# A Mamba and gated-MLP sandwich on 8 cores: all four channel chunks of the causal convolution on TensorE

**Profile.** The page is one execution under the profiler, slowest core; times in us unless marked ns, Lnnn a source line. Parts: engine busy times, 40 slices in busy tenths (PEclk is TensorE's granted clock), DMA queues, the critical chain, the costliest instruction groups (busy, mean ns, idle before and its releaser), DMA issues. The chain is left out here.

```text
span 1306.8 us, 10184 instructions; the slowest of 8 cores (1289.2 to 1306.8 us)
## 1 busy us (share of the span) xinstructions
PE 838.3 (64%) x3420; PEld 614.8 (47%) x3420; DVE 1096.4 (84%) x964; ACT 647.8 (50%) x1021; POOL 614.8 (47%) x167
## 2 busy tenths in 40 slices
PE   8437655784668646774479467764556325559996
PEld 6124344543455335543364355544431124548886
DVE  4898899899988899889998898889989899984312
ACT  4445743574337634574446544573467545321421
POOL 1085455644555446554565354644696366611000
PEclk9768777886778777876777566876577665658887
DMA  9860035101410033002410132002001800562000
GB/s 273 242 184 0 3 103 161 33 3 64 147 46 1 18 136 128 33 2 68 157 33 3 48 131 100 33 3 96 33 1 24 251 1 1 146 172 61 1 1 18
DMA packets 25798, 96.59 MB, mean 74 GB/s; under 512 B 5200, under 2 KB 11600, under 8 KB 18064
## 3 DMA queue, kind: packets, MB, share of 16 engines
q1 hardware_dynamic: 22080, 84.37, 20.4%
q0 software_dynamic: 3664, 11.53, 3.1%
HBM read 94.85 MB, written 1.05 MB: 73 GB/s over the span
## 5 line engine op out<-in xcount | busy, mean ns | idle before, releaser
L1011 POOL TENSOR_TENSOR hx<-dtu,b_all 128x2048 f32<-128x2048 f32 x128 | 581.6, 4546 | 507.0 <-DVE hx L924 366.3
L481 PE MATMUL bank<-ident,hx 128*128 128x128 f32 x1792 | 337.7, 369 | 296.8 <-DVE hx L924 296.8
L722 ACT ACTIVATE bank<-dt,aneg 128x512 f32<-128x512 f32 x512 | 338.2, 684 | 264.1 <-DVE hx L907 262.4
L481 PEld LDWEIGHTS bank<-ident,hx 128*128 128x128 f32 x1792 | 308.8, 196 | 335.9 <-DVE hx L924 326.2
L907 DVE TENSOR_TENSOR_SCAN hx<-bank,hlast,hx 128x512 f32<-128x512 f32 x256 | 309.0, 1263 | 28.9 <-ACT bank L722 28.9
L907 DVE TENSOR_TENSOR_SCAN hx<-bank,hx 128x512 f32<-128x512 f32 x256 | 294.1, 1203 | 40.5 <-ACT bank L722 40.4
L924 DVE TENSOR_TENSOR hx<-hx,c_all 128x2048 f32<-128x2048 f32 x112 | 260.1, 2322 | 6.4 <-DVE hlast L913 0.4
L420 PE MATMUL bank<-hnT,win 128*128 128x512 f32 x112 | 69.0, 756 | 50.2 <-ACT gate L651 35.8
L505 PE MATMUL bank<-wout,xi 128*128 128x256 f32 x224 | 63.6, 454 | 8.3 <-DVE xi L932 8.3
L420 PEld LDWEIGHTS bank<-hnT,win 128*128 128x128 f32 x112 | 26.4, 254 | 82.9 <-issue 33.8
L409 PE MATMUL bank<-hnT,win 128*128 128x512 f32 x128 | 61.6, 638 | 1.8 <-ACT hnT L606 1.8
(11 more groups left out here) (112 smaller groups left out, 939.6 us busy)
## 6 DMA issues: line engine op xcount, KB each, us to landing
b_all<-bc_rows SPq DMA_DIRECT2D x32, 1024.0 KB, 5.2
c_all<-bc_rows SPq DMA_DIRECT2D x28, 1024.0 KB, 5.9
h_True<-h_dram POOLq DMA_DIRECT2D x2, 4096.0 KB, 21.2
win<-w_in_dram SPq DMA_DIRECT2D x4, 1024.0 KB, 5.7
hx<-h_dram SPq DMA_DIRECT2D x4, 1024.0 KB, 11.0
w_True<-w_dram POOLq DMA_DIRECT2D x3, 1024.0 KB, 12.0
wout<-w_out_dram SPq DMA_DIRECT2D x4, 512.0 KB, 4.7
dt<-h_dram SPq DMA_DIRECT2D x2, 1024.0 KB, 9.3
```

The lines of the kernel that those rows point to most:

```text
L481: i = pe.matmul(ysum[c % 2][:, t * P:(t + 1) * P], buffer(u, k)[:, n, t * P:(t + 1) * P], ident[:], is_transpose=True, start=False, stop=( ...
L722: act.activation(slot[n][:], dt[u % 2][:, c, :], ACT.Exp, scale=aneg[:, col:col + 1]).then_inc(decay_made, 1)
L1011: pool.tensor_tensor(buffer(u, k)[:], dtu[u % 2][:, c:c + 1, :].to_broadcast([P, GROUP, TOK]), b_all[g][:], ALU.mult).then_inc(inject_made, 1)
```

**Timings so far.**

| what | before |
|---|---|
| time, median of 3 runs | 1314.5 us |
| the profiled execution: time / span of its slowest core | 1308.94 us / 1306.8 us |
| spans of the 8 cores | 1289.2 to 1306.8 us |
| VectorE (DVE) busy | 1096.4 us, 84% |
| TensorE (PE) busy | 838.3 us, 64% |
| ScalarE (ACT) busy | 647.8 us, 50% |
| GpSimd (POOL) busy | 614.8 us, 47% |
| mean granted TensorE clock of that core | 0.730 |

**Task.**

```python
def mamba_mixer(x, ipw, cw, cb, xpw, dtw, dtb, A_log, Dp, opw):   # 4 layers, D = 256, E = 512, 16 states
    xz = einsum('bld,ed->ble', x, ipw)
    xi, z = split(xz, 2, axis=-1)
    xc = causal depthwise convolution of xi, 4 taps per channel (cw)
    u = silu(xc + cb)
    xdb = einsum('ble,re->blr', u, xpw)
    dt_in, Bm, C = split(xdb, [16, 32], axis=-1)
    dt = softplus(einsum('blr,er->ble', dt_in, dtw) + dtb)
    h_t = exp(dt_t * A) * h_(t-1) + dt_t * u_t * B_t              # 16 states per channel
    y_t = sum over the states of h_t * C_t
    y = (y + u * Dp) * silu(z)
    return einsum('ble,de->bld', y, opw)
```

**Patch.** TensorE convolves chunks 0 to 3, VectorE none. The matrices of the diagonals double from 8 to 16 per layer. ScalarE evicts each chunk of the projection once (into the convolution's input) and each convolved chunk once. The tables get places for four convolutions; in a full stage the first two stand at one place. The waits for the buffer of `uu` move from the projection's eviction to that of the convolution. The scratch memory of dynamic DMA is set to 8192 bytes, since the diagonals take more of the on-chip memory.

```diff
-PE_CONV = (2, 3)
-DVE_CONV = (0, 1)
+PE_CONV = (0, 1, 2, 3)
 TENSOR_AT = {
-    "full": {... "x0": 3.5, "x2": 4, "conv0": 4.5, "conv1": 5, "xdb": 6.5, "dt": 7,
+    "full": {... "x0": 3.5, "x2": 4, "conv0": 4.5, "conv1": 4.5, "conv2": 5, "conv3": 5.5, "xdb": 6.5, "dt": 7,
-    "state": {... "x0": 5, "x2": 5.5, "conv0": 6.5, "conv1": 7, "xdb": 9.5, "dt": 10.5,
+    "state": {... "x0": 5, "x2": 5.5, "conv0": 6, "conv1": 6.5, "conv2": 7, "conv3": 7.5, "xdb": 9.5, "dt": 10.5,
 SCALAR_AT = {
-    "full": {... "y0": 4.5, "conv0": 5, "conv1": 5.5, "silu": 6, "xdb": 6.5, ...
+    "full": {... "y0": 4.5, "conv0": 5, "conv1": 5, "conv2": 5.5, "conv3": 6, "silu": 6, "xdb": 6.5, ...
-    "state": {... "y0": 6.5, "conv0": 7, "conv1": 7.5, "silu": 8.5, ...
+    "state": {... "y0": 6.5, "conv0": 6.5, "conv1": 7, "conv2": 7.5, "conv3": 8, "silu": 8.5, ...
 VECTOR_AT = {
-    "full": {... "residual1": 1.5, "convolve": 5.5, "rest": 8.5, ...
+    "full": {... "residual1": 1.5, "rest": 8.5, ...
-    "state": {... "residual1": 2.25, "convolve": 6.5, "rest": 12.25, ...
+    "state": {... "residual1": 2.25, "rest": 12.25, ...
             def take_xi(v, tiles):
-                if v >= 2:
-                    act.wait_ge(skip_summed, EC * (outputs(v - 2) + 1))
-                    act.wait_ge(dtu_made, EC * (v - 1))
                 for c in tiles:
                     act.wait_ge(xi_full, EC * v + c + 1)
                     from_x = work_bank("x", v, c)
-                    if c in DVE_CONV:
-                        tap = V_CONV + c * TAPS + TAPS - 1
-                        act.activation(uu[v % 2][:, c, :], from_x[:], ACT.Identity, scale=vec[:, tap:tap + 1],
-                                       bias=vec[:, V_CBIAS + c:V_CBIAS + c + 1]).then_inc(conv_taken, 1)
                     act.activation(xi[:, c, TAPS - 1:], from_x[:], ACT.Copy).then_inc(xi_made, 1)
             def take_conv(v, n):
                 c = PE_CONV[n]
+                if v >= 2:
+                    act.wait_ge(skip_summed, EC * (outputs(v - 2) + 1))
+                    act.wait_ge(dtu_made, EC * (v - 1))
                 act.wait_ge(conv_full, len(PE_CONV) * v + n + 1)
             def silu_u(v):
                 act.wait_ge(conv_taken, EC * (v + 1))
-                act.wait_ge(conv_done, len(DVE_CONV) * (TAPS - 1) * (v + 1))
-            def convolve(v):
-
-                dve.wait_ge(lead_made, v + 1)
-                before = len(DVE_CONV) * (TAPS - 1) * v
-                for tap in range(TAPS - 1):
-                    for n, c in enumerate(DVE_CONV):
...
-                        dve.scalar_tensor_tensor(out=uu[v % 2][:, c, :], in0=xi[:, c, tap:tap + TOK],
-                                                 scalar=vec[:, col:col + 1], in1=uu[v % 2][:, c, :],
-                                                 op0=ALU.mult, op1=ALU.add).then_inc(conv_done, 1)
-            convolve(0)
-    nc = bacc.Bacc("TRN2", target_bir_lowering=False, num_devices=CORES)
+    nc = bacc.Bacc("TRN2", target_bir_lowering=False, num_devices=CORES, dynamic_dma_scratch_size=8192)
```

More of the change, by code:

```diff
@@ L57 @@
     "full": {"tail": 0, "squares": 1.5, "z3": 2, "normalise": 2.5, "hnT": 3, "x0": 3.5, "x2": 4, "y0": 4.5,
-             "conv0": 5, "conv1": 5.5, "silu": 6, "xdb": 6.5, "dt": 7, "exp": 7.5, "y1": 8.5, "ln": 9, "skip": 10.5,
+             "conv0": 5, "conv1": 5, "conv2": 5.5, "conv3": 6, "silu": 6, "xdb": 6.5, "dt": 7, "exp": 7.5, "y1": 8.5, "ln": 9, "skip": 10.5,
              "z01": 11.5, "y2": 12.5, "z2": 14.5},
     "state": {"tail": 0, "squares": 2.5, "z3": 3, "normalise": 4, "hnT": 4.5, "x0": 5, "x2": 6, "y0": 6.5,
-              "conv0": 7, "conv1": 7.5, "silu": 8.5, "xdb": 9.5, "dt": 10.5, "exp": 11.5, "y1": 12, "ln": 12.5,
+              "conv0": 6.5, "conv1": 7, "conv2": 7.5, "conv3": 8, "silu": 8.5, "xdb": 9.5, "dt": 10.5, "exp": 11.5, "y1": 12, "ln": 12.5,
               "skip": 14.5, "z01": 12.5, "y2": 13, "z2": 14.5}}
 VECTOR_AT = {
-    "full": {"gate3": 0.5, "residual0": 1.25, "residual1": 1.5, "convolve": 5.5, "rest": 8.5, "sum": 9.5,
+    "full": {"gate3": 0.5, "residual0": 1.25, "residual1": 1.5, "rest": 8.5, "sum": 9.5,
              "gate0": 10.75, "gate1": 11.75, "gate2": 14.75},
-    "state": {"gate3": 1.25, "residual0": 1.75, "residual1": 2.25, "convolve": 6.5, "rest": 12.25, "sum": 13.5,
+    "state": {"gate3": 1.25, "residual0": 1.75, "residual1": 2.25, "rest": 12.25, "sum": 13.5,
               "gate0": 15, "gate1": 15, "gate2": 15}}
@@ L226, in build @@
         lead_made, tail_saved, diag_made = sem("lead_made"), sem("tail_saved"), sem("diag_made")
-        conv_done, skip_summed = sem("conv_done"), sem("skip_summed")
+        skip_summed = sem("skip_summed")
         rest_made, dt_made, dtu_made = sem("rest_made"), sem("dt_made"), sem("dtu_made")
@@ L293, in await_taken @@
             elif what == "conv":
-                engine.wait_ge(conv_taken, EC * v + len(DVE_CONV) + i + 1)
+                engine.wait_ge(conv_taken, EC * v + i + 1)
             elif what == "xdb":
@@ L611, in lead @@
                     act.wait_ge(conv_full, len(PE_CONV) * v)
-                    act.wait_ge(conv_done, len(DVE_CONV) * (TAPS - 1) * v)
                     act.wait_ge(rest_made, 2 * v)
@@ L952, in around @@
                 if has_next(u):
-                    if at == place["convolve"]:
-                        convolve(v)
                     if at == place["rest"]:
```

**After the run.** The edit cost 2.2% of the run time.

The changed kernel takes 1337.38 us (median of 4 runs, 1336.25 to 1345.15); beside it the kernel before took 1313.1 us. The ratio is 1.0219, with a 95% interval of 1.0151 to 1.0286: slower by about 2%. That is 24 us between the two medians, 29 us by the ratio, and 29 us between the two profiled executions.

The account below looks back on a forecast made before the run. VectorE was taken to set the pace in the stages. Six full stages at +4.2 us (+25 us), less 6 us for spared evictions, plus a little for doubled diagonals: about +19 us on 1314.5, forecast 1333 us, 1304 to 1350.

Parts of the forecast that it names:

- VectorE's relief: 48 VectorE operations (32.7 us) go, 42 of them in seven stages preparing a next one: about 4.1 us each, some 29 us.
- The Silu begins 6.7 us later: In the stage shown, ScalarE's Silu needs all four TensorE chunks, so its table load, at 418.75 before, begins 6.7 us later.
- The freed 4.1 us turn into 8 us of wait: VectorE could start the next scans at 424.1, but late decays hold them to about 432.4: 4.2 us later than before.
- ScalarE's spared evictions: ScalarE evicts chunks 0 and 1 from the projection once less, which may give back 1 us a stage, -6 us.
- The start waits for DMA and stays: Start of the kernel, ahead of the stages: bound by DMA, so claimed to keep its time.
- The state-only stage is level: The stage that only carries the state has a freer TensorE and was taken to keep its time.
- Nothing in the stage gives the delay back: Later in a full stage, projection and softplus wait behind the same Silu, so the 4.2 us are not recovered.
- the other way out: ScalarE's slack absorbs the later Silu, seven stages keep 4.1 us: about 286 us past 1000 (1286); faster by over 1%, 0.14.
- my 19 us: Net loss forecast for the whole kernel: about +19 us on 1314.5, from +25 us in six full stages and -6 us.

**Why the prediction was right.**

I forecast 1333 us (1304 to 1350), slower; measured were 1337.4 us, a ratio of 1.0219 (1.0151 to 1.0286). The main cause is the Silu that waits for TensorE: four convolutions take it 14 us instead of 7 in each stage, in front of the one Silu of ScalarE, whose next decays are queued behind it. In a full stage that prepares the next one, counted from its first scan, the Silu starts after 61.3 instead of 54.0 us, and the stage takes 148.0 instead of 143.0 us. With half of TensorE's taps left out and all else of the change kept it took 142.1 us; with the full convolution but the Silu and its successors one step later, behind the next decays, 143.4 us.

- *VectorE's relief is real, 4.1 us in each of seven stages, about 29 us.* The total is right: the kernel before with VectorE's taps left out and nothing in their place took 1281.2 us, a ratio of 0.9788. The place is not: a full stage became 2.9 us shorter, the stage that only carries the state 4.4 us, and 3.6 us came off at the start.
- *The Silu begins 6.7 us later.* Right: 7.3 us on average (54.0 to 61.3).
- *The freed 4.1 us turn into 8 us of wait, a net of +4.2 us a stage.* Right: the delays in the stage shown add up to 8.2 us, the time from the first scan of step 6 to that of step 7 grew by 8.4 to 8.5 us, and the net was +4.9 us. But the delay is made of three pieces where I had one: 1.10 us behind an eviction, 2.77 us in a VectorE operation held up by GpSimd, 4.31 us behind the Silu. I had not seen the middle one. It adds nothing to the sum: with TensorE's sums moved ahead so that it vanished, one core's wait for decays grew by 23 us, from 92.4 to 115.3 us, and its span stayed (1325.1 and 1325.4 us).
- *ScalarE's spared evictions give back 1 us a stage.* Wrong. The stages grew by 4.9 us, not by 3.2: six stages cost 30 us where I had 19. The step from 4 to 5 did become 0.8 us shorter (9.9 to 9.1 us), but it lies ahead of the wait for the Silu, and time won there is waited away behind it.
- *The start waits for DMA and stays.* Wrong: the first scan came 3.6 us later (76.8 to 80.4 us). Before, VectorE came to its part of the softplus behind its last wait for DMA and found its input ready; after the change it waited 6.58 us there for ScalarE (core 7), whose diagonals took 4.76 us instead of 2.43 (core 4) and whose Silu waited for all of the four convolutions. With half of the taps the first scan came at 73.8 us.
- *The state-only stage is level, because TensorE is freer there.* Right in size (115.1 and 115.5 us), not in its reason: TensorE's longer convolution took about 5 us there as well, and the relief covered it. With half of TensorE's taps the stage took 110.1 us.
- *Nothing in the stage gives the delay back, and ScalarE has no slack to absorb it* (the other way out, 1286 us). Right; even with the Silu close to its old time (half of the taps, 55.0 us) the stage was only 0.9 us shorter than before, because VectorE, 4 us earlier, then waited for the decays behind the Silu. The relief needs a Silu that moves up with it: with VectorE's taps left out it started at 53.0 us and the stage took 140.1 us.

The two terms that were missed add to each other: 11 us more in the stages and 3.6 us more at the start, less 1.3 us behind the last scan, bring my 19 us to the 32 us of the median core. That the measured time came out so near the forecast is in part luck. The slowest core of before lay further above its median than that of after, 14 us against 11, which leaves 29 us between the profiled executions; the medians of all executions lie 24 us apart.

The trace agrees with the Trainium skill (SBUF — State Buffer, "SBUF: two separate sides"), which describes a port pair that VectorE and GpSimd share as "an exclusive lock, not a bandwidth split": the operation that saves the last state took 3.00 us instead of 0.23, and ended 0.03 us after GpSimd's product. The same page of the Trainium skill says, under "Who interferes with whom", that a VectorE instruction with at most one SBUF input, outside its two-port modes, does not contend with GpSimd. The scans agree, which take one of their two streams from a bank: four took 4.56 us beside a GpSimd product of 4.52 us.

**What to carry to other kernels.**

Before moving work off the busiest engine, find the join that the moved work feeds (the one operation that needs all of its results, here the Silu), and ask when that join now starts and what is queued behind it in the same engine's order; here a relief of 4 us in front of a join that came 7 us later was a loss. Where the work must move, try the join behind the work that is due next: here one step was worth 4.6 us a stage (148.0 to 143.4 us), though the kernel was still no faster than before (1322.7 us, a ratio of 1.0112). And when two delays lie in front of the same wait, taking the smaller one away moves time into the other; judge by the stage, not by the operation that became short.

**What the runs showed of the hardware.**

- A VectorE operation that is held up by GpSimd is shown as long, not as late. The operation that saves the last state (4 elements a partition) took 3.00 instead of 0.23 us and ended with GpSimd's product; VectorE's product took 5.0 instead of 2.3 us and ended 2.15 us behind it. On the slowest core these two groups were busy for 16.5 us more with the same work.
- A GpSimd product of 4.5 us cost VectorE nothing where it started right behind VectorE's product and ran beside the scans (423.51 us in the stage shown, scans from 423.25 us, 4.56 us for four). When TensorE's sums let it go late, it ran into the operations behind the scans. From 90 us to the end of the stages GpSimd's wait for TensorE went from 73.3 to 145.1 us.
- TensorE convolved at full granted clock (1.00, the level of 2.4 GHz) in the stretch shown, 3.5 us for a chunk of four taps, and the mean clock of the cores was not lower with 33 us more of TensorE work (medians of the two dies 0.769 and 0.778, against 0.747 and 0.759).
